# Cross attention: the mask added on VectorE with the extremum of each head

**Profile.** The page is one execution under the profiler, slowest core; times in us unless marked ns, Lnnn a source line. Parts: engine busy times, 40 slices in busy tenths (PEclk is TensorE's granted clock), DMA queues, the critical chain, the costliest instruction groups (busy, mean ns, idle before and its releaser), DMA issues. The chain is left out here.

```text
span 617.7 us, 12935 instructions
## 1 busy us (share of the span) xinstructions
PE 539.3 (87%) x4922; PEld 331.1 (54%) x4922; DVE 415.4 (67%) x1037; ACT 322.5 (52%) x807; POOL 192.8 (31%) x288
## 2 busy tenths in 40 slices
PE   4577788999999999768996679998998999999994
PEld 3333444435555666446553555666676866655553
DVE  5764864663454664898569966747557577778994
ACT  2413445457677585695644346544675546363440
POOL 5832200043236443432621031001013222344653
PEclk9965999999999999998997799999999999999998
DMA  8600000000021000000238105210000000403001
GB/s 305 261 1 2 2 2 3 1 3 2 1 69 69 0 2 1 2 2 1 68 107 265 28 3 169 80 30 3 4 2 3 2 3 2 137 2 128 10 1 34
DMA packets 25815, 27.92 MB, mean 45 GB/s; under 512 B 18177, under 2 KB 22794, under 8 KB 24858
## 3 DMA queue, kind: packets, MB, share of 16 engines
q1 hardware_dynamic: 25754, 27.10, 13.3%
HBM read 22.14 MB, written 4.75 MB: 44 GB/s over the span
## 5 line engine op out<-in xcount | busy, mean ns | idle before, releaser
L817 POOL TENSOR_TENSOR A_l0x_prob<-A_l0x_prob,A_l0x_inverted_sums 128x256 f32<-128x256 f32 (+1 forms) x32 | 26.2, 841 | 51.2 <-DVE A_l0x_inverted_sums L928 51.2
L817 POOL TENSOR_TENSOR B_l0x_prob<-B_l0x_prob,B_l0x_inverted_sums 128x256 f32<-128x256 f32 (+1 forms) x32 | 26.4, 846 | 44.4 <-DVE B_l0x_inverted_sums L928 44.4
L2086 PE MATMUL A_banks<-A_moe_xT,w_moe_rows 128*128 128x512 f32 x72 | 35.3, 599 | 0.0
L2086 PE MATMUL B_banks<-B_moe_xT,w_moe_rows 128*128 128x512 f32 x72 | 34.4, 596 | 0.1
L330 DVE TENSOR_REDUCE B_l0a_nmax<-B_banks 128x2 f32<-128x512 f32 x32 | 21.5, 688 | 16.9 <-PE B_banks L226 12.2
L330 DVE TENSOR_REDUCE A_l0a_nmax<-A_banks 128x2 f32<-128x512 f32 x32 | 21.4, 689 | 15.6 <-PE A_banks L226 11.8
L911 DVE TENSOR_REDUCE A_l0x_nmax<-A_banks 128x2 f32<-128x256 f32 (+1 forms) x32 | 16.3, 550 | 20.2 <-PE A_banks L986 20.2
L835 ACT ACTIVATE B_l0x_prob<-B_banks,B_l0x_nmax 128x128 f32<-128x128 f32 x64 | 26.0, 420 | 5.8 <-DVE B_l0x_nmax L911 5.5
L364 ACT ACTIVATE A_l0a_expT<-A_banks 128x512 f32<-128x512 f32 x32 | 18.2, 597 | 19.1 <-PE A_banks L316 19.1
L835 ACT ACTIVATE A_l0x_prob<-A_banks,A_l0x_nmax 128x128 f32<-128x128 f32 x64 | 26.1, 427 | 2.3 <-DVE A_l0x_nmax L911 2.3
L852 ACT ACTIVATE B_l0x_probT<-B_banks 128x384 f32<-128x384 f32 x32 | 15.7, 491 | 22.1 <-PE B_banks L998 22.0
(11 more groups left out here) (613 smaller groups left out, 1577.2 us busy)
## 6 DMA issues: line engine op xcount, KB each, us to landing
w_toeplitz_rows<-in_toeplitz_rows SPq DMA_DIRECT2D x1, 3072.0 KB, 15.2
w_moe_rows<-in_moe_rows SPq DMA_DIRECT2D x1, 2304.0 KB, 9.5
w_l1x_rows<-in_l1x_rows SPq DMA_DIRECT2D x1, 2048.0 KB, 7.6
A_l1x_values<-A_l1a_v_tokens SPq DMA_DIRECT2D x4, 512.0 KB, 2.9
A_l1x_v_groups<-A_l1x_values SPq DMA_DIRECT2D x16, 128.0 KB, 3.2
B_l1x_values<-B_l1a_v_tokens SPq DMA_DIRECT2D x4, 512.0 KB, 4.2
B_l1x_v_groups<-B_l1x_values SPq DMA_DIRECT2D x16, 128.0 KB, 3.2
w_l0x_vo_rows<-in_l0x_vo_rows SPq DMA_DIRECT2D x1, 1024.0 KB, 8.3
```

The source lines that it names most:

```text
L817: ins = pool.tensor_tensor(pair, pair, bcast(rz[:, g % 2, i, :], 2, n), ALU.mult)
L2086: pe.matmul(hidden_bank(k)[:, :], w["moe_w3" if which else "moe_w1"][:, ORDER[i], part, :], xT[:], start=True, stop=True).then_inc(s_h.sem, 1)
```

**Old kernel.**

- time, median of 3 (lowest, highest): 621.79 us (620.93, 621.86)
- the profiled execution: its time, its span: 619.62 us, 617.7 us
- TensorE busy: 539.3 us (87%)
- TensorE weight loads: 331.1 us (54%)
- VectorE busy: 415.4 us (67%), 1037 instructions
- ScalarE busy: 322.5 us (52%)
- GpSimd busy: 192.8 us (31%)
- mean granted TensorE clock: 0.954

**Computes.**

```python
dots = jnp.einsum('bhid,bhjd->bhij', qh, kh) * SCALE
mask_value = -jnp.finfo(dots.dtype).max
dots = jnp.where(mask[:, None, None, :], mask_value, dots)
causal = jnp.triu(jnp.ones((n, n), dtype=bool), k=1)
dots = jnp.where(causal[None, None, :, :], mask_value, dots)
attn = jax.nn.softmax(dots, axis=-1)
out = jnp.einsum('bhij,bhjd->bhid', attn, vh)
```

**Change tried.** TensorE no longer adds the mask. VectorE adds it in one instruction for each head and each query block, a `tensor_tensor_reduce` that reads the bank and the mask, writes the masked scores into the ring `prob` and the extremum into `nmax`. Queries are scaled by the negated factor and the mask is positive, so the extremum is a minimum and equals the negated maximum. ScalarE's exponential reads and writes the ring in place with a scale of -1. The wait for the ring's slot moves from ScalarE to VectorE, the wait for the mask leaves TensorE, and the next pair's scores wait for the extremum in place of the exponential. The turns of all engines but SyncE are written anew; their strings are cut here.

```diff
--- before.py
+++ after.py
@@ -797,12 +798,12 @@
         yield 1.6
         yield 2.5
         w.ready(pool, lane, "padding")
-        pool.tensor_scalar(pad, pad8[:].bitcast(U8), -BIG, None, ALU.mult).then_inc(s_neg.sem, 1)
+        pool.tensor_scalar(pad, pad8[:].bitcast(U8), BIG, None, ALU.mult).then_inc(s_neg.sem, 1)
         pool.wait_ge(*s_neg(1))
         for b in range(NB):
-            pool.tensor_tensor(mask_q[:, b, 0:P], pad[:, b, 0:P], w["mask_q32"][:], ALU.add)
+            pool.tensor_tensor(mask_q[:, b, 0:P], pad[:, b, 0:P], w["mask_q32"][:], ALU.subtract)
             pool.tensor_copy(mask_q[:, b, P:2 * P], pad[:, b, 0:P])
-            pool.tensor_tensor(mask_q[:, b, 2 * P:3 * P], pad[:, b, P:S], w["mask_q32"][:], ALU.add).then_inc(s_mask.sem, 1)
+            pool.tensor_tensor(mask_q[:, b, 2 * P:3 * P], pad[:, b, P:S], w["mask_q32"][:], ALU.subtract).then_inc(s_mask.sem, 1)
         pool.wait_ge(*s_cs(1))
         pool.tensor_copy(csumB[:], bcast(csum[:], NB, P)).then_inc(s_cb.sem, 1)
         w.loaded(pool, "l0x")
@@ -829,10 +830,9 @@
             b, c = divmod(g, HP)
             h = 2 * c + u % 2
             act.wait_ge(*s_mx(g + 1))
-            if u >= RING:
-                act.wait_ge(*s_tr(u - RING + 1))
             for i, (at, n) in enumerate(((0, P), (P, S))):
-                ins = act.activation(prob[:, u % RING, at:at + n], bank[u % 2][:, at:at + n], ACT.Exp, bias=nmax[:, b, i, h:h + 1],
+                part = prob[:, u % RING, at:at + n]
+                ins = act.activation(part, part, ACT.Exp, bias=nmax[:, b, i, h:h + 1], scale=-1.0,
                                      accum_out=zsum[:, g % 2, i, u % 2:u % 2 + 1])
             ins.then_inc(s_ex.sem, 1)
 
@@ -865,7 +865,7 @@
 
         def queries(c):
             dve.wait_ge(*s_q(c + 1))
-            dve.tensor_scalar(qT[:, c, :], q_bank(c)[:, :], float(HD) ** -0.5, None, ALU.mult).then_inc(s_qo.sem, 1)
+            dve.tensor_scalar(qT[:, c, :], q_bank(c)[:, :], -float(HD) ** -0.5, None, ALU.mult).then_inc(s_qo.sem, 1)
 
         def update(t):
             b, c = divmod(t, SB)
@@ -907,8 +907,12 @@
                 if c == 0:
                     dve.wait_ge(*s_mask(b + 1))
                 dve.wait_ge(*s_s(p + 1))
-                for i, (at, n) in enumerate(((0, P), (P, S))):
-                    ins = dve.tensor_reduce(nmax[:, b, i, 2 * c:2 * c + 2], lane.banks[:, 0:2, at:at + n], AX, ALU.max, negate=True)
+                if 2 * p >= RING:
+                    dve.wait_ge(*s_tr(2 * p + 2 - RING))
+                for j in range(2):
+                    for i, (at, n) in enumerate(((0, P), (P, S))):
+                        ins = dve.tensor_tensor_reduce(prob[:, (2 * p + j) % RING, at:at + n], bank[j][:, at:at + n], mask_q[:, b, at:at + n],
+                                                       1.0, 3e38, ALU.add, ALU.min, accum_out=nmax[:, b, i, 2 * c + j:2 * c + j + 1])
                 ins.then_inc(s_mx.sem, 1)
             if p < NP and c == 0:
                 dve.wait_ge(*s_mx(p + 1))
@@ -971,19 +975,15 @@
 
         def scores(p):
             b, c = divmod(p, HP)
-            if c == 0:
-                pe.wait_ge(*s_mask(b + 1))
             if b == 0:
                 pe.wait_ge(*s_qo(c + 1))
                 pe.wait_ge(*s_kvo(JOBS))
             if p:
-                pe.wait_ge(*s_ex(2 * p))
+                pe.wait_ge(*s_mx(p))
             for j in range(2):
-                pe.matmul(bank[j][:, 0:P], head(qT, b, c, j, 0, P), head(kT, b, c, j, 0, P), start=True, stop=False, skip_group_check=True)
+                pe.matmul(bank[j][:, 0:P], head(qT, b, c, j, 0, P), head(kT, b, c, j, 0, P), start=True, stop=True, skip_group_check=True)
             for j in range(2):
-                pe.matmul(bank[j][:, P:W], head(qT, b, c, j, P, P), head(kT, b, c, j, 0, S), start=False, stop=False, skip_group_check=True)
-            for j in range(2):
-                ins = pe.matmul(bank[j][:, 0:W], w["ident_bf"][:], mask_q[:, b, :], start=False, stop=True, skip_group_check=True)
+                ins = pe.matmul(bank[j][:, P:W], head(qT, b, c, j, P, P), head(kT, b, c, j, 0, S), start=False, stop=True, skip_group_check=True)
             ins.then_inc(s_s.sem, 1)
 
         def transposed(u):
@@ -2388,33 +2388,33 @@
 TURNS = {
     "tensor":
-        "A4 W1 A6 W1 A23 B2 A2 B1 A2 B1 A6 B1 A4 B1 A2 B2 A2 B1 A5 B2 A2 B1 A3 B1 A1 B1 A1 B1 A3 B1 A1 B1 A1 B3 A6 B3 A2 B3 A2 B3 A4 B3 A2 B1 A1 B1 A1 B1 A2 B1 "
...
+        "A4 W1 A5 W1 A23 B1 A3 B1 A3 B2 A4 B2 A3 B2 A1 B1 A6 B1 A4 B1 A1 B1 A4 B1 A1 B1 A1 B1 A5 B2 A5 B2 A1 B1 A2 B2 A1 B1 A1 B2 A1 B1 A3 B3 A4 B3 A2 B2 A1 B1 "
...
```

More of the change, by code:

```diff
@@ L2390 @@
     "tensor":
[8 rows of a table removed]
-    "vector":
[9 rows of a table removed]
-    "scalar":
[5 rows of a table removed]
[8 rows of a table added]
+    "vector":
[9 rows of a table added]
+    "scalar":
[5 rows of a table added]
     "gpsimd":
-        "A12 B1 A3 B2 A1 B13 A11 B1 A1 B3 A2 B1 A2 B1 A1 B1 A1 B1 A2 B1 A1 B2 A2 B1 A1 B6 A1 B2 A1 B1 A2 B1 A1 B1 A1 B1 A1 B7 A8 B2 A2 B2 A1 B2 A2 B2 A1 B3 A1 "
-        "B1 A1 B2 A7 B1 A3 B2 A1 B2 A1 B2 A1 B7 A1 B1 A1 B2",
+        "A15 B2 A1 B14 A11 B2 A2 B2 A1 B1 A2 B1 A1 B1 A1 B1 A2 B1 A1 B2 A2 B1 A1 B6 A1 B2 A1 B1 A3 B2 A2 B8 A8 B2 A2 B1 A1 B3 A2 B2 A1 B3 A2 B1 A1 B2 A6 B1 A2 "
+        "B2 A2 B2 A1 B2 A1 B6 A1 B2 A1 B2",
     "sync":
```

**After the run.** The edit saved 1.6% of the run time.

The changed kernel takes 610.76 us (median; 608.76 to 614.77), the kernel before 621.69 us beside it. The ratio on record is 0.9841, 95% interval 0.9814 to 0.9868, a gain of 9.9 us; the quotient of the two medians, 0.9824, would say 10.9 us.

What follows compares the result with a forecast made beforehand. The prediction took TensorE to bound the changed part up to about 245 us and VectorE behind that. 7.5 us less and 4.3 us more made about 3.2 us less: 618.5 us, from 611 to 627.

Steps and rivals of the forecast that it cites:

- TensorE bounds the kernel up to 245 us, and gets back 7.5 us: Ahead of 245 us, removing two mask products saves TensorE 0.34 us a pair in 22 of 32 pairs: 7.5 us less.
- VectorE's new form costs 4.3 us: Behind 245 us, four VectorE instructions take 1.45 us a pair against 1.02, 0.43 more in 10 pairs: 4.3 us more.
- The strongest way to the other side, a read of the accumulator behind each instruction: Separate 213 ns accumulator reads on VectorE add 0.85 us a pair, 8.5 us in the 10 late pairs: 627 us.
- Freed banks and a shorter chain: Score banks free at the extremum and a shorter scores-extremum-exponential chain could win the whole 7.5 us and more: 612 us.
- ScalarE unchanged in count and order: In the changed part, 137 to 301 us, ScalarE's exponentials keep their count and order; no term in the sum.

**Why the prediction was right in its direction and too small.**

The forecast was 618.5 us, 3.2 less than before; measured are 610.76 us, 9.9 us less by the ratio of 0.9841 (10.9 by the medians), and a little past the lower end of the range given, 611.

**The main cause.** Two things carry the gain. The first is TensorE's own time: taking the two mask products of each pair off TensorE, and nothing else, took the kernel from a ratio of 1.0040 to 0.9923 to the kernel before, 7.3 us, in the old turns (the engines' orders of the kernel before); in the new turns it is worth 5 us. The second is the next scores starting at the extremum and no longer at the exponential, in turns that use it: together 5.1 us on top of the first, of which at least 1.6 come from the new turns in later parts of the kernel. The early release and the new turns pay only together. The early release in the old turns took the kernel from 615.8 to 616.4 us, a ratio of 0.9923 and 0.9912 (nothing measurable). The new turns with the late release (scores waiting for the exponential again) lost 7 us, from 615.8 to 623.3 us, and in the kernel before they lost 7 us too, 629.1 against 621.4 us. With both, the kernel takes 610.8 us. Against this stands a cost of 2.5 us for the new instructions on VectorE and ScalarE.

**TensorE bounds the kernel up to 245 us, and gets back 7.5 us.** Right. The sum was 22 pairs times the 0.34 us between the start of the mask products and the start of the next product; measured in the old turns were 7.3 us, with an uncertainty of some 2 us. Reading the distance of starts (0.34 us for both products), not the length on the page (331 ns for each of the two), gave the size. The place is borne out by the traces of the two kernels that differ in the products alone: without them lane A's cross attention starts 1.1 us later (its first weight load at 135.3 against 134.2 us), and its last exponential starts 3.5 us earlier (229.9 against 233.4 us). In the new turns the same products were worth only 5 us. A reason is in the traces: with the products back, TensorE's transposes wait 5.1 us for copies and normalized rows, without them 7.8 us, so 2.7 us of what was taken off TensorE turned into waits.

**VectorE's new form costs 4.3 us.** Right in sign, too large. The step that failed is the price: the lengths of four instructions were added up to 1.45 us (they measured 0.28, 0.42, 0.28 and 0.42), though each starts before the one ahead of it has ended, and the sum was set against the 1.02 us from the first start to the last end of two reductions, which overlap with their follower too. By starts it is 1.10 us from the first of the four to the next piece of work against 0.91 before, so 0.2 us a pair in place of 0.43, and 2 us in the ten pairs behind 245 us. The kernel before with the new instructions alone, its products, late release and turns kept, was 2.5 us slower than before (ratio 1.0040, 1.0020 to 1.0059).

**The strongest way to the other side, a read of the accumulator behind each instruction.** The reads are there, but take 80 ns where 213 ns were taken from ScalarE, and each starts with the instruction behind it. All of the new form, reads included, costs 0.2 us a pair, where the reads alone were feared to cost 0.85. The Trainium skill, in VectorE: DVE Perf Modes, section "Two Vector instructions with no wait between them", says that an operation that also writes out its accumulator is two instructions, the main one and a read; the trace agrees, with 64 reads for 64 instructions in each lane.

**Freed banks and a shorter chain.** This was named as what could bring 612 us, but given no term in the sum, and the new turns were given none either. It is the step that failed most: of the 6.7 us that the forecast was short by the ratios, the early release and the new turns are 5.1 and VectorE's price is 1.8; the products, 7.3 for 7.5 us, take 0.2 off. The turns decide whether an earlier signal is used: TensorE goes through a fixed list. With the late release TensorE's scores waited for exponentials 6.8 us in the old turns and 17.1 us in the new ones, and lifting these waits gained nothing in the old turns and 12 us in the new ones. In the old turns 4.8 of the 6.8 us came back, as waits of the transposes for ScalarE's copies and GpSimd's rows, and 6.1 of them lay behind 245 us, where TensorE has slack. In the new turns only 5.8 of the 17.1 us came back.

**ScalarE unchanged in count and order.** Right within a turn list, but its exponentials became dearer, now out of SBUF in place: the next one starts 0.49 us behind one of 256 columns where it was 0.45, and 0.39 us behind one of 128 columns where it was 0.35. An estimate from these: 0.04 us for each of 128, 5 us of ScalarE's time, and its busy time in the whole kernel did rise by 6.0 us. The forecast put this at nothing. How much of the 2.5 us of the new instructions is ScalarE's share was not taken apart.

Open: how the 5.1 us divide. The new strings reorder the steps of all parts of the kernel, and from the second layer's cross attention to the end they save 1.6 us or more in every kernel that has them, also in those with the late release. That leaves some 3.5 us for the early release together with its turns, about as much as the uncertainty of such a step. What is beyond doubt is the 12 us that the late release costs in the new turns.

**What to carry to other kernels.**

Where engines follow a written order, a signal that comes earlier can be worth nothing until the order is moved to use it; price the two together. A wait that is lifted is not yet time gained: look for the next link of the chain, where it may come back. Price short instructions of one engine by the distance of their starts, also where the nearest row is of another operation. Work taken off the engine that is full is worth, as a first estimate, its distance of starts times the number of pieces inside that stretch, and less where that engine then finds something to wait for (5 us in place of 7 here). An order written anew acts on every part of the kernel: compare traces behind the changed part too.

**What the runs showed of the hardware that was not expected.**

The time of the changed kernel followed its mean granted TensorE clock: 608.76 us at 0.964, 610.11 at 0.958, 611.42 at 0.953 and 614.77 at 0.948. In other kernels the tie was looser: the changed kernel with the late release took 621.43 us at 0.960 and 621.93 us at 0.951. In the trace of after the clock was 0.89 from 245 to 260 us and 0.91 from 260 to 275, means between the level of 2.4 GHz (1.00, granted from 137 to 245 us) and that of 1.2 GHz (half); TensorE had been busy 14.33 us of 15 in the stretch ahead, and 12.07 of 15 where the clock fell. In the trace of before the same two stretches had 1.00, at about the same load, 12.01 and 11.74 us, and the clock fell to 0.89 one stretch later:

```profile
245.00:260.00 15.00, 12.01 (x101) 8.29 (x99) 11.40 (x38) 7.94 (x29) 6.38 (x12) 1.00 0.01 2
...
275.00:290.00 15.00, 11.97 (x102) 9.60 (x102) 12.15 (x29) 9.56 (x26) 3.18 (x4) 0.89 0.00 1
```

The Trainium skill, TensorE: Matmul & The Clock Gate, section "Part 1: The HAM clock gate", says that the gate follows how busy TensorE has been; the trace agrees in that the clock fell as the load did, but two executions with nearly the same load there did not get the same clock. So part of what a change gives TensorE in slack may be taken back by its clock, and one profile is not enough to size a change of 1%.
